# An eight-core transformer kernel: order of the lookup, of the memory projection and of tile 0's work

## The edit

ScalarE makes no leaves any more: GpSimd makes all 64. The bits of the next piece are taken between the picks of the present one, and a leaf waits only for the pick that frees its buffer. The context's buffers lie in three regions by lifetime, so that tile 0's feed-forward and retrieval reuse only what is free early. The memory projection leaves the context stream and becomes a stream of its own (m), in banks that attention uses; tile 0's feed-forward no longer waits for it, and tile 1's attention and the first scores and retrieved products of retrieval do. Context pairs 2 and 3 come after the start of tile 0's attention, which has a stream of its own (a0, a1). In evaluations 1 and 2 heads 6 and 7 have their relu on VectorE instead of ScalarE. Small vectors come in one load, the other inputs are packed by partition on the host, all loads are issued by SyncE, and 46 warm-up transposes take the place of 32. The solver's steps are cut finer, so that those of the two tiles can alternate.

```diff
-ACT_HEADS = (0, 8, 8, 6)
+ACT_HEADS = (0, 6, 6, 6)
...
+EARLY_BYTES, PAIR_BYTES, MEMORY_BYTES = 18 * 1024, 20 * 1024, 10 * 1024
...
-    TURN_BANK = (0, 1, 0, 1, 0, 6)
-    ROWS_BANK = (2, 3, 2, 6, 7)
+    BANK = (2, 3, 1, 7, 6, 3)
     V_BANK = (4, 5, 5, 5)
-    UNIT_BANK = (1, 3, 6, 7)
-    Q_BANK = (0, 2)
-    MEMORY_BANKS = (7, 5, 6, 7, 5, 6, 7, 5)
-    WARM_UPS = 32
+    Q_BANK = (0, 1)
+    EARLY = 3
+    MEMORY_BANKS = (4, 0, 3, 4, 0, 3, 4, 0)
+    WARM_UPS = 46
...
+        early, pairs, memory, mem = (regions[n][0] for n in ("early", "pairs", "memory", "rest"))
+        home = lambda p: early if p < 2 else pairs
+        self.x = [home(p).take(f"x_ctx{p}", [P, 2, C]) for p in range(self.PAIRS)]
+        self.norm_own, self.unit_q = early.take("norm_own", [P, QT, C]), early.take("unit_q", [P, QT, 2, C])
+        self.w = {n: (early if n == "q" else pairs).take(f"w_{n}", [P, KC, C]) for n in "qkv"}
+        self.norm_T = {i: (early if i <= self.OWN else pairs).take(f"norm_T{i}", [P, KC, 2 * P]) for i in range(self.PAIRS + 1)}
+        self.square, self.unit = pairs.take("square", [P, 2, BANK]), pairs.take("unit", [P, 2, BANK])
+        self.mem_x, self.mem_T = memory.take("mem_x", [P, MC, MW]), memory.take("mem_T", [P, MEM])
...
+    def pe_mem_turn(self, pe):
+
+        pe.wait_ge(self.mem_normed, MC)
+        pe.wait_ge(self.g.attention.probs_ready, self.g.attention.number(1, 0, 0))
+        for c in range(MC):
+            last = pe.transpose(self.ps[:, self.BANK[self.MEM], c * P:(c + 1) * P], self.mem_x[:, c, :], self.g.ident[:, :])
+        last.then_inc(self.mem_turned, 1)
...
-            pe.wait_ge(self.kT_taken, 4)
+            pe.wait_ge(self.g.attention.y_taken, GROUPS)
         elif n == 1:
-            pe.wait_ge(self.v_taken, 4)
+            pe.wait_ge(self.g.attention.maps_done, GROUPS)
...
+        return (1, 5, 3, 7, 2, 6, 4, 0)
...
+    def dve_bit(self, dve, n, k):
         cols = slice(n * self.PIECE, (n + 1) * self.PIECE)
-        if n:
-            dve.wait_ge(self.pick_done, n * self.PICKS)
-        arrays = (self.gate_loaded, DMA), (self.up_loaded, DMA), (self.down_loaded, 2 * DMA)
-        for a, loaded in enumerate(arrays):
-            if cols.start < sum(self.COLS[:a + 1]) and cols.stop > sum(self.COLS[:a]):
-                dve.wait_ge(*loaded)
-        for k in range(self.BITS):
-            dve.tensor_scalar(self.bit[k][:, :], self.idx[:, cols], 1 << k, None, ALU.bitwise_and).then_inc(self.bits_done, 1)
-
-    def await_bits(self, engine, n):
-
-        engine.wait_ge(self.bits_done, (n + 1) * self.BITS)
+        if k == 0:
+            for part, loaded in self.idx_loaded.items():
+                first, end = self.columns(part)
+                if first <= cols.start < end:
+                    dve.wait_ge(loaded, DMA)
+            if n:
+                self.await_leaves(dve, n - 1)
+        elif n:
+            dve.wait_ge(self.pick_done, self.picked(n - 1, k))
+        dve.tensor_scalar(self.bit[k][:, :], self.idx[:, cols], 1 << k, None, ALU.bitwise_and).then_inc(self.bits_done, 1)
+
+    def await_leaves(self, dve, n):
+
+        dve.wait_ge(self.leaf_by_pool, sum(len(self.on_pool(m)) for m in range(n + 1)))
+        if n >= self.EARLY:
+            dve.wait_ge(self.leaf_by_act, sum(len(self.on_act(m)) for m in range(n + 1)))
+
+    def await_leaf_room(self, engine, n, k):
+
+        engine.wait_ge(self.bits_done, n * self.BITS + (1 if k else self.BITS))
+        if n and k:
+            level = next(level for level in range(1, self.BITS) if k >> level - 1 & 1)
+            engine.wait_ge(self.pick_done, self.picked(n - 1, level))
...
-        self.g.context.await_all(dve)
...
+        self.g.context.await_pairs(pe)
...
+            self.g.context.await_memory(pe)
...
+            self.g.context.await_keys(pe)
...
 INTERLEAVED = {
     "pe":
-        "p*16 a p*2 a*4 p*2 a*3 p a*2 p*3 a p*3 a p a p a*3 x0 a*5 x0 a*2 x0 a*7 x0 a x0 a x0*3 x1 x0 x1*5 x0 x1*3 r0*3 x1 r0*2 r1 r0 "
-        "r1*5 r0*10 r1*10 r0*10 r1*10 r0*6 x0*2 r1*5 x0 r1 x0 x1*2 x0*2 x1 x0*3 x1*6",
+        "p*12 a0 p a0*4 p a0 p a0*3 m p a0 m p m a0 m*2 a0 p*2 m*3 p m x0 a1 x0*2 a1*2 x0 a1*6 x0*3 a1 x0 a1 x0 a1*3 x0 a1*3 r0 a1 r0 "
+        "a1 r0 a1 r0*2 x1 r0 x1*9 r1*4 r0 r1*2 r0*9 r1*8 r0 r1 r0 r1 r0*8 r1*10 r0*6 x0*2 r1*6 x1 x0 x1 x0*4 x1 x0*2 x1*6",
     "act":
-        "p*22 a*2 p*2 a*2 p*2 l*2 a l*2 p a*2 p*3 a p*2 l p a l*2 a l x0 a*3 x0 a l*4 a*3 x0 a l*2 x0 l x0 l x1*3 l x1 l*2 x1 l x0 "
-        "r0*2 x1 r0*2 r1 r0*2 r1 l r0*4 r1 l*3 r0*4 r1*3 r0*5 r1*3 r0*2 r1 r0*2 r1*4 r0*2 r1*3 r0*2 r1*4 r0*4 r1*2 r0*4 r1*4 r0*5 r1*2 "
-        "r0*2 r1*2 r0 l*3 r1*4 r0*2 l r0 r1*7 r0*2 r1*2 r0*4 r1*4 r0*4 r1*4 r0*7 r1*4 r0*2 r1*7 x0 r1 x0 r1 x0 x1 x0 x1*3",
+        "p*15 a0 p a0 m a0*2 p a0 p a0 m*2 p*2 a0 p m p*2 m*2 p*2 m*2 x0 a1 x0*2 a1*3 x0 a1*2 x0 a1*3 x0 a1 r0 a1 r0*2 x1*2 r0*3 x1*3 "
+        "r0*3 x1 r0*3 r1*2 r0*4 r1*2 r0*2 r1*2 r0*3 r1*3 r0*4 r1*3 r0*3 r1*7 r0*3 r1*2 r0*4 r1 r0 r1 r0*2 r1*2 r0*2 r1*2 r0 r1 r0*3 "
+        "r1*3 r0*3 r1*7 r0*3 r1*2 r0*2 r1*4 r0*4 r1*3 r0*2 r1*3 r0 r1*9 x0*4 x1*4",
     "dve":
-        "p*19 l p*2 l p*3 l*4 a p l*2 p a p l*2 a x0*2 l*3 a l x0 l*3 a l x0 a x1 x0*2 x1 l x0 l*3 x0 x1 x0 x1*3 l x1*2 l x1 l r0*2 l "
-        "r0*9 r1 r0 r1 r0*6 r1 r0*3 r1 r0*5 r1 r0*2 r1 r0 r1*3 r0 r1*3 l r1*9 r0*2 r1*8 r0*2 r1 r0*8 l r0*8 r1 r0 r1 r0 r1 r0*3 r1 r0 "
-        "r1 r0*3 r1*7 r0 l r1 l r1*8 r0*2 r1*8 r0 r1 l r0*8 r1 r0 r1 r0*5 r1 r0 r1 r0 r1 r0 r1 r0 r1*2 r0 r1*4 r0*7 r1*3 r0 r1*6 l "
-        "r1*9 x0*3 l x0 x1*3 x0*3 x1*4",
+        "p*9 l p l p*3 l m p*2 l*2 p l m l m l m l p l*3 a0 l*3 p l a0 l*2 p l p m p l m a0 x0 l*2 x0 l*5 x0 l*2 x0 l*6 x0 l a1 x0 l*4 "
+        "x0*3 l*5 a1 l*2 r0 a1 x1 r0 x1 l r0 l r0*5 x1 r0*3 x1 r0 x1 r0 x1 r0*5 x1*2 r0 x1 r0*20 r1*17 r0*2 r1*3 r0 r1 r0*2 r1 r0 r1 "
+        "r0 r1 r0 r1 r0 r1 r0 r1 r0 r1 r0 r1 r0 r1 r0 r1*8 r0*6 r1 r0*18 l r1*3 r0 r1*10 r0 r1 r0 r1*6 r0*2 r1 r0 r1 r0 r1 r0 r1 r0 r1 "
+        "r0 r1 r0 r1 r0 r1 r0 r1 r0 r1 r0 r1*8 r0*3 r1 r0*20 r1 r0 r1*7 r0 r1*30 l x0 l r1 l*2 x0 l x0 l*2 x1*2 x0 x1 x0*3 x1*4",
     "pool":
-        "p*5 l*8 p l*8 x0 l*7 x1 l*2 x0 l*3 x1 l*8 x0 x1",
+        "p*5 l*7 p l p m l*16 x0 l*23 x0 l*9 x1 l*4 x1 l*4 x0 x1",
 }
 
 
 CONTEXT_ORDER = {
     "pe":
-        "turn 0, rows 0, turn 1, rows 1, turn 2, rows 2, turn 3, turn_keys 0, rows 3, turn 4, rows 4, turn_keys 1, values 0, "
-        "turn_queries 0, turn_queries 1, values 1, values 3, turn_keys 3, values 4, turn_keys 4, turn 5, memory 0, "
-        "memory 1, memory 2, memory 3, memory 4, memory 5, memory 6, memory 7",
+        "turn 0, rows 0, turn 1, rows 1, turn 2, rows 2, turn_keys 0, values 0, turn_keys 1, values 1, turn_queries 0, "
+        "turn_queries 1, turn 3, rows 3, turn 4, rows 4, values 3, values 4, turn_keys 3, turn_keys 4",
     "act":
-        "turned 0, squares 0, turned 1, root 0, squares 1, turned 2, root 1, squares 2, turned 3, root 2, squares 3, turned 4, "
-        "root 3, turn_keys 0, squares 4, root 4, turn_keys 1, values 0, turn_queries 0, turn_queries 1, values 1, exps 0, "
-        "values 3, turn_keys 3, values 4, turn_keys 4, turned 5, memory 0, memory 1, memory 4, memory 5, memory 6, memory 7",
+        "turned 0, squares 0, turned 1, root 0, squares 1, turned 2, root 1, squares 2, turn_keys 0, root 2, values 0, turn_keys 1, "
+        "turn_queries 0, turn_queries 1, values 1, turned 3, squares 3, turned 4, squares 4, root 3, root 4, values 3, values 4, turn_keys 3, "
+        "turn_keys 4",
     "dve":
-        "moments 0, normalise 0, moments 1, normalise 1, moments 2, normalise 2, sums 0, units 0, moments 3, sums 1, normalise 3, units 1, "
-        "sums 2, moments 4, units 2, normalise 4, sums 3, masks 0, lambda_sums 0, units 3, sums 4, units 4, lambda 0, moments 5, "
-        "normalise 5, memory 2, memory 3",
+        "moments 0, moments 1, normalise 0, moments 2, normalise 1, normalise 2, sums 0, units 0, sums 1, units 1, masks 0, sums 2, "
+        "units 2, moments 3, moments 4, normalise 3, normalise 4, sums 3, sums 4, units 3, units 4",
     "pool":
-        "rstd 0, rstd 1, rstd 2, rstd 3, rstd 4, rstd 5",
+        "rstd 0, rstd 1, rstd 2, fill 0, fill 1, rstd 3, rstd 4",
 }
 
 
-def context_parts():
-    for engine, steps in CONTEXT_ORDER.items():
+MEMORY_ORDER = {
+    "pe":
+        "mem_turn 0, memory 0, memory 1, memory 2, memory 3, memory 4, memory 5, memory 6, memory 7",
+    "act":
+        "exps 0, mem_turned 0, memory 0, memory 1, memory 4, memory 5, memory 6, memory 7",
+    "dve":
+        "mem_moments 0, lambda_sums 0, mem_normalise 0, lambda 0, memory 2, memory 3",
+    "pool":
+        "mem_rstd 0",
+}
...
+    def bit(n, k):
+        if n < pieces:
+            yield "dve", ("lut_bit", n, k)
+
+    def leaves(n):
+        if n < pieces:
+            for k in LutWeights.on_pool(n):
+                yield "pool", ("lut_leaf", n, k)
+            for k in LutWeights.on_act(n):
```

(123 more changed lines are left out.)

306 lines of the change are left out of this document (154 added, 152 removed).

## The program it belongs to

```
x = x + causal_attention(layernorm(x))    # 8 heads, two score maps per head, y1 - lambda * y2
x = x + silu_ffn(layernorm(x))            # hidden width 1024
# retrieval from a memory of 256 rows, 8 heads of 128, 3 steps:
Q = layernorm(layernorm(x)) @ Wq.T;  K, V = (layernorm(memory) @ W.T for W in (Wk, Wv))
for _ in range(3): Q = entmax15(Q @ K.T * beta) @ V
x = x + Q @ Wo.T
# feed-forward of width 688 whose weights come from a table of 16 values:
w = lut[idx]                              # for gate, up and down
x = x + (silu(x1 @ w_gate.T) * (x1 @ w_up.T)) @ w_down.T,   x1 = layernorm(x)
```

## Baseline

| | |
|---|---|
| time, median of 2 runs | 257.64 us (256.83 to 258.46) |
| time of the profiled execution | 258.54 us |
| its span, slowest core | 256.7 us |
| spans of the 8 cores | 253.2 to 256.7 us |
| VectorE busy | 189.8 us (74%) |
| ScalarE busy | 164.8 us (64%) |
| TensorE busy | 192.3 us (75%) |
| GpSimd busy | 43.5 us (17%) |

### One profiled run, no edit

One profiled execution on the slowest core, in us unless ns is written; L12 is line 12 of the kernel. 1 busy time (PEld: TensorE's weight loads), 2 busy tenths in 40 slices (PEclk: granted clock), 3 DMA queues, 4 the chain that ended last, 5 costly groups with the idle time before them and its releaser, 6 DMA issues.

```text
span 256.7 us, 4082 instructions; the slowest of 8 cores (253.2 to 256.7 us)
## 1 busy us (share of the span) xinstructions
PE 192.3 (75%) x1422; PEld 162.0 (63%) x1422; DVE 189.8 (74%) x589; ACT 164.8 (64%) x332; POOL 43.5 (17%) x98
## 2 busy tenths in 40 slices
PE   7477989999989899996009757509499104999995
PEld 7355867765776898994009646409479104899883
DVE  0668739792747687899999999999999999940311
ACT  2043667959696736345989778679996789872110
POOL 7221191305040325231000000002200000010100
PEclk9889999999999999999655979966959755999999
DMA  6649999200000000000000000000000000000000
GB/s 124 183 122 332 320 256 314 78 3 0 3 0 3 3 0 1 3 0 0 0 0 3 3 0 0 0 0 4 0 0 0 1 0 1 3 0 3 0 20 20
DMA packets 9060, 11.56 MB, mean 45 GB/s; under 512 B 1824, under 2 KB 7504, under 8 KB 9040
## 3 DMA queue, kind: packets, MB, share of 16 engines
q1 hardware_dynamic: 7504, 10.45, 13.4%
q10 hardware_dynamic: 1536, 0.86, 1.4%
HBM read 11.04 MB, written 0.26 MB: 44 GB/s over the span
## 4 chain that ended last, share of the span: by engine, by line
PE 50%; DVE 35%; ACT 9%; issue 2%; DMA 2%; POOL 0%; POOLq 0%
DVE r_stats L1110 13%; PE banks L831 10%; PE banks L297 7%; PE banks L684 6%; ACT r_over L1091 6%; DVE r_top L1058 5%; PE banks L854 5%; PE banks L654 5%; PE banks L1175 3%; PE banks L924 3%; DMA x_ctx<-in_x_ctx 2%; PE banks L1021 2%; PE banks L1033 1%; PE banks L1049 1%; PE banks L451 1%
## 5 line engine op out<-in xcount | busy, mean ns | idle before, releaser
L1091 ACT ACTIVATE r_over<-r_scores,r_nt 128x256 f32<-128x256 f32 x132 | 54.6, 495 | 11.7 <-DVE r_nt L1158 8.0
L1175 PE MATMUL banks<-ident,r_over 128*128 128x128 f32 x96 | 19.1, 380 | 39.3 <-ACT r_over L1091 39.2
L1175 PEld LDWEIGHTS banks<-ident,r_over 128*128 128x128 f32 x96 | 16.8, 200 | 42.0 <-issue 40.9
L1049 PE MATMUL banks<-r_K,r_xi 128*128 128x256 f32 x96 | 24.8, 406 | 9.5 <-ACT r_xi L1041 6.8
L1110 DVE BATCH_NORM_STATS2 r_stats<-r_over 128x6 f32<-128x512 f32 x48 | 30.5, 685 | 0.3
L1049 PEld LDWEIGHTS banks<-r_K,r_xi 128*128 128x128 f32 x96 | 18.5, 202 | 13.3 <-ACT r_xi L1041 7.7
L562 POOL TENSOR_SCALAR idx<-lut_bit,lut_delta,lut 128x536 f32<-128x536 int32 x8 | 6.3, 788 | 119.5 <-DVE lut_bit L550 119.5
L1033 PE MATMUL banks<-r_scores,r_V 128*128 128x128 f32 x192 | 25.1, 293 | 0.8 <-ACT r_scores L1181 0.8
L1033 PEld LDWEIGHTS banks<-r_scores,r_V 128*128 128x128 f32 x192 | 24.6, 210 | 1.2 <-ACT r_scores L1181 1.1
L1081 ACT ACTIVATE r_scores<-banks,r_start 128x256 f32<-128x256 f32 x48 | 18.7, 466 | 8.9 <-DVE r_start L1074 8.9
L569 ACT ACTIVATE lut_leaf<-lut_bit,lut,lut_delta 128x536 f32<-128x536 int32 x28 | 21.9, 827 | 1.6 <-DVE lut_bit L550 1.5
(11 more groups left out here) (149 smaller groups left out, 371.3 us busy)
## 6 DMA issues: line engine op xcount, KB each, us to landing
x_ctx<-in_x_ctx SPq DMA_DIRECT2D x4, 256.0 KB, 9.4
w_gate<-in_w_gate SPq DMA_DIRECT2D x1, 1024.0 KB, 10.6
w_up<-in_w_up SPq DMA_DIRECT2D x1, 1024.0 KB, 13.4
w_down<-in_w_down SPq DMA_DIRECT2D x1, 1024.0 KB, 18.9
r_wq<-in_Wq SPq DMA_DIRECT2D x1, 1024.0 KB, 10.3
r_wo<-in_Wo SPq DMA_DIRECT2D x1, 1024.0 KB, 10.3
idx<-in_gate_idx SPq DMA_DIRECT2D x1, 688.0 KB, 15.6
idx<-in_up_idx SPq DMA_DIRECT2D x1, 688.0 KB, 20.8
```

The source lines that it names most:

```text
L1049: last = pe.matmul(self.ps[:, self.bank("scores", s, pair), j * MEM:(j + 1) * MEM], self.xi[:, h, :], self.g.r_K[:, self.heads[h], :], sta ...
L1091: act.activation(self.over[:, h, :], self.S[:, h, :], ACT.Relu, bias=self.vec["nt"][:, h:h + 1]).then_inc(self.act_relu, 1)
L1175: last = pe.transpose(self.ps[:, self.bank(*use), (h % 2 * MC + c) * P:(h % 2 * MC + c + 1) * P], self.over[:, h, c * P:(c + 1) * P], self ...
```

## A guess before measuring

TensorE was taken to set the pace before about 112 us, VectorE from there to 207 us. From 257.6 us, 9 for retrieval's earlier start and 3 at the kernel's start left about 245.5; predicted 245 us, range 236 to 254.

## On the chip

New time over old: 0.9752, so faster.

The changed kernel takes 251.87 us (median of 11 runs, 251.13 to 252.58) beside 258.32 us for the kernel before on the same chip: a ratio of 0.9752, 95% interval 0.9727 to 0.9777. That is faster by 6.45 us, half of the 12.6 us forecast; the time lies in the range of 236 to 254 us. The profiled execution took 252.24 us, its slowest core 250.4 us (before: 258.54 and 256.7 us).

The account below looks back on a forecast made before the run.

Parts of the forecast that it names:

- The sign and the place of the gain: Ahead of retrieval: tile 0's queries and first scores issue before tile 1's attention end and feed-forward, counted as 9 us.
- GpSimd makes all 64 leaves at 794 ns, which fits ahead of 100 us: Lookup ahead of retrieval: GpSimd's 51 us of leaves were said to fit before 100 us.
- Inside retrieval the work hardly changes, net about 0: In retrieval: 11 picks, 7.6 us, move out and 24 relus, 8.3 us, come to VectorE; net about 0.
- Frees an engine that isn't the limit: In retrieval: ScalarE loses 24 relus at 495 ns and all leaves, but was not held to be the limit.
- At the start of the kernel perhaps 3 us: Kernel start: packed loads, longer warm-up and tile 0's feed-forward not awaiting the memory projection give perhaps 3 us.
- The end: Last 50 us: order kept, and the last picks, about 8 us, fall where VectorE is idle.
- The strongest way to no gain: GpSimd's in-order queue and 3 us pick blocks cost each tile 5 us, relus 8.3 us uncovered: near 260 us.

## Looking back

### Why the prediction was half right

The main cause of the outcome: the first maximum that VectorE takes for tile 0's retrieval, which opens the long stretch in which VectorE is the limit, moved from 109.5 to 100.2 us, because TensorE has less work ahead of it (88.0 us busy, 97.8 before). Retrieval then lasts 117.8 us where it lasted 115.2, and what follows it 32.4 us where it was 32.0. That leaves 6.3 us of the span. Half of the 12.6 us forecast is missing because the prediction put the leaves on GpSimd at no cost (they cost 5.9 us) and the change inside retrieval at none (2.6 us); against these two the order freed 2.9 us more than forecast.

**The sign and the place of the gain: right.** The forecast put it at an earlier start of retrieval, since tile 0's queries and first scores now stand ahead of the end of tile 1's attention and of its feed-forward. With this order alone undone in the changed kernel, so that retrieval stands behind all of tile 1's feed-forward, the first maximum moved to 123.2 us and the time from 251.9 to 270.8 us. A later or earlier start passes on to the end for the most part: 23.0 us later gave 18.9 us more, 5.6 us earlier (with narrow leaves, below) gave 5.9 us less.

**"GpSimd makes all 64 leaves at 794 ns, which fits ahead of 100 us": wrong, and the main reason why half of the gain is missing.** 51 us of leaves do fit by sum, but they stand in a loop: a leaf waits for the pick that frees its buffer, the next picks wait for the leaves. And they overlap VectorE's picks and bits, which the leaves of before mostly did not (the longest of its leaves took 910 ns, of the changed kernel's 1871). A leaf then took 1045 ns in the mean, a bit 537 in place of 431, and a pick into idx 861 in place of 750. With the leaves cut from 536 to 8 columns from the second piece on, the same kernel took 246.0 us, with the first maximum at 94.6 us and the chain ahead of it on TensorE. So 5.9 us are lost to the leaf work that this leaves out. The long bits and picks of the trace (0.80 us at 59.96, 1.12 us at 58.16) lie where leaves run, and with narrow leaves their means are 436 and 750 ns. The Trainium skill, "SBUF — State Buffer", section "Who interferes with whom", says that VectorE and GpSimd share one port pair by an exclusive lock, and that a VectorE instruction with two SBUF inputs contends with a GpSimd instruction that reads SBUF. By that rule a pick and a leaf run one after the other, and either can be the one that waits. The trace agrees: beside leaves the pick at 58.16 us took 1.12 us, while those at 59.18 and 60.76 took 0.74 us and the leaves there 1.33 and 1.10 us. What part of the 5.9 us is stretched operations and what part is waiting was not separated: over the whole kernel narrow leaves took 6.2 us off the busy time of bits and picks, and 5.6 us off VectorE's waits for the last leaf ahead of the next piece's first bit.

**"Inside retrieval the work hardly changes, net about 0": the sum was near, the length was not; 2.6 us.** VectorE's busy time there went from 109.3 to 110.6 us: picks and bits fell from 12.0 to about 4 us, relus rose from 3.0 to 10.4, and the prediction left out that the end of tile 1's attention and its feed-forward, now behind the start of retrieval, bring about 4 us of steps of their own. With all of tile 1's feed-forward ahead of retrieval it lasted 113.3 us, 4.5 us less.

**"Frees an engine that isn't the limit": wrong.** The prediction counted the 24 relus moved to VectorE as a plain cost, 8.3 us, and relief of ScalarE as worth nothing. With the relus put back on ScalarE the changed kernel took 258.9 us, ratio 1.002 to the kernel before: VectorE lost 7.5 us of relus and gained 10.0 us of waits for ScalarE's, and retrieval lasted 124.1 us. So the changed order by itself makes retrieval 8.9 us longer, and the move of relus takes 6.3 us of that back; without it the whole gain is gone. In the order of before the same move costs 7 us (265.2 us). The price of a relu hangs on the order. Why was not tested. It may be that in the order of before, where the tiles alternate, the other tile's work covers ScalarE's latency, and that in long blocks of one tile its solver is a chain through both engines. Each order was also laid out for its own split, which alone could favour that split.

**"At the start of the kernel perhaps 3 us": did not show.** In the first 30 us TensorE was busy 23.8 us, before 21.5 us, and 14 more warm-up transposes are 2.4 us of that. Tile 0's attention is added to x 4.1 us earlier (at 53.6 in place of 57.7 us); with context pairs 2 and 3 moved behind its start, order explains this as well as loads do, and the two were not separated. Start and early order together gave 9.3 us of the forecast 12. With narrow leaves it would have been 14.9 us, so the estimate of what they free was low, and the leaves hid it. That the kernel with narrow leaves comes within 1 us of the forecast of 245 us is luck in part: this error and the 2.6 us in retrieval nearly cancel.

**The end: right.** 32.0 us before and 32.4 after. Ten picks, 7.3 us, now lie behind the last threshold, where one lay before, at a cost of at most 0.4 us.

**The strongest way to no gain** named the right mechanism, picks and leaves holding up other steps; its terms add up to 263.8 us (245.5, twice 5, and 8.3), not to about 260. One such delay stands in the trace: tile 0's reciprocal root on GpSimd waited behind a leaf, VectorE waited 2.15 us for it, and the step behind it took 0.89 us beside the next leaf, where it takes 0.41 for tile 1:

```profile
90.05 0.89 DVE L956 TENSOR_SCALAR norm_x<-X,r_mean_var,r_rv 128x256 f32<-128x256 f32 x1 [2.15 <-POOL r_rv L952]
```

In all, leaf work took 5.9 us of the gain, not all of it. The 8.3 us that were added for relus had the wrong sign in this order.

### What to carry to other kernels

Before moving work to an engine that looks idle (GpSimd was 17% busy), draw the loop that the work stands in, and cost it at the duration that it has beside the partner's operations, not at that of a trace where the two didn't overlap. In a pipeline that ends in a long stage at full load, cut each trace at the first and the last instruction of that stage: start, length and rest then say which part of a change did what. Here most of each microsecond of start passed on to the end. A split between two engines belongs to one order of the work (the same move of 24 relus was worth 7.0 us in one order and cost 7.0 us in the other); when the order changes, try the split again in both directions.

### What the runs showed that I had not expected

A GpSimd leaf of 128x536 took 787 ns at least and up to 1871 ns beside VectorE; in the kernel whose leaves cover 8 columns, one of 128x8 took 340 ns at least and 603 ns in the mean, up to 1549. So it took 340 ns with next to no columns, and nearly half of the mean comes on top of that:

```profile
L620 POOL TENSOR_SCALAR lut_leaf<-lut_bit,lut_delta,constants 128x8 f32<-128x8 int32 x49 | 28.8, 603 | 133.6 <-DVE lut_leaf L640 129.7 <-DVE idx L640 3.9
```

One of the two normalisations norm_own took 2745 ns, the other 396, where both took about 410 before. The long one began at 11.6 us, beside GpSimd's memsets of unit_q (0.95 us from 11.49 us on) and V (1.80 us from 12.38 us on), which the change puts there; the line gives shortest, median and longest of the two:

```profile
L288 DVE TENSOR_SCALAR norm_own<-X,p_mean_var,p_rstd x2: 396/1570/2745, 11.6 to 14.3; 128x256 f32<-128x256 f32 x2
```

And attention and feed-forward in turn on ScalarE cost 11 table loads of 1283 ns, where there were 5, or 7.7 us more of ScalarE, at no cost in time that shows: in an execution with 4 loads, the exponential of tile 1's attention replaced by silu, the start and the end stood where they were. The Trainium skill, "ScalarE: Activation LUTs", section "What ACT_TABLE_LOAD costs", gives the same 1283 ns and a drain beside it; the trace agrees on the load and shows no gap of a drain's size around it (the instruction before ended at 59.13 us, the load began at 59.15, and the exponential followed at 60.44).
